# Float32r products for the routed experts, weights split beside the mamba loop, and shared blocks four and four

## What was changed

It does the following:

- Each routed product becomes three float32r products (high by high, high by low, low by high). The activations are split in the loop: ScalarE copies the transposed rows out of PSUM as the high part, VectorE subtracts that for the low part (`x_low`, `h_low`).
- The routed weights are split one expert per mamba block: loaded, copied by ScalarE, subtracted by GpSimd, and both parts stored off the chip; they are loaded back during routing.
- The residual rows are stored off the chip in the mamba loop and loaded back in tiles for the final stage.
- Four shared blocks run beside routing and four after the loop (before: five and three), with a new order of the final tiles (`SEQ`).
- Three gathers at the end that no tile needed are dropped (75 before, 72 after), and the loop's look-ahead is arranged anew.
- In the final stage the row sums come from the mixing instruction's accumulator and the sums of squares from ScalarE, in place of VectorE's `bn_stats`; the last addition moves from GpSimd to VectorE.

```diff
+    x1_dram = nc.dram_tensor("residual", (TOK, DM), F32, kind="Internal").ap()
+    w12x_dram = nc.dram_tensor("w12_parts", (2, P, KD, NE * 2 * EI), F32, kind="Internal").ap()
+    w3x_dram = nc.dram_tensor("w3_parts", (2, EK, 2 * NE, DM), F32, kind="Internal").ap()
...
-        hb = he_sh[:].rearrange("p a t -> p (a t)")
-        xsT = hb[:, 0:2 * DM].rearrange("p (a k t) -> p a k t", a=2, k=KD)
-        heT = hb[0:EK, 2 * DM:4 * DM].rearrange("p (a k t) -> p a k t", a=2, k=2)
...
-        HB = 5
+        w3_hi = sb("w3_hi", [EK, 2 * NE, DM], F32R)
...
-        for n in (1, 2, 3, 4, 0):
+        for n in (3, 2, 1, 0):
             fr[n] = turned(halved, n)
...
-        SEQ = [0, 1, 2, 10, 11, 3, 12, 13, 4, 5, 14, 15, 6, 7, 8, 9]
+        SEQ = [0, 1, 8, 9, 2, 10, 11, 3, 12, 13, 4, 5, 14, 15, 6, 7]
...
+            def load_parts(e):
+
+                sp.dma_start(wp_lo[0:EK, 0:W3C].bitcast(F32).rearrange("p (k n) -> p k n", k=2),
+                             w3_d[:, 2 * e:2 * e + 2, :]).then_inc(s_wp, 16)
...
+            def store_parts(e):
+
+                sp.wait_ge(wpl_ready, 2 * e + 2)
+                for h, part in ((0, wp_hi), (1, wp_lo)):
+                    sp.dma_start(w3x_dram[h, :, 2 * e:2 * e + 2, :],
+                                 part[0:EK, 0:W3C].bitcast(F32).rearrange("p (k n) -> p k n", k=2)).then_inc(s_wps, 16)
+                    sp.dma_start(w12x_dram[h, :, :, e * 2 * EI:(e + 1) * 2 * EI],
+                                 part[:, W3C:].bitcast(F32).rearrange("p (k n) -> p k n", k=KD)).then_inc(s_wps, 16)
+
+            def store_x1(i):
+
+                sp.wait_ge(x1_ready, (i + 1) * CH)
+                sp.dma_start(x1_d[:, i * CH:(i + 1) * CH, :], xa[:, i * CH:(i + 1) * CH, :]).then_inc(s_x1, 16)
...
+            store_x1(NB - 1)
 
...
-            sp.dma_start(w3_s[:], w3[SI:, :].rearrange("(k p) n -> p k n", p=EK)).then_inc(s_w3, 16)
+
+            sp.wait_ge(s_wps, 64 * NB)
+            sp.wait_ge(flo_ready, 2 * NB)
+            sp.dma_start(w12_r[:, 1, 1, :].bitcast(F32), w12x_dram[1, :, 1, :]).then_inc(s_w12, 16)
+            sp.dma_start(w3_lo[:].bitcast(F32), w3x_dram[1]).then_inc(s_w12, 16)
+            sp.dma_start(w3_hi[:].bitcast(F32), w3x_dram[0]).then_inc(s_w12, 16)
 
             for q in range(HB):
-                if q == 3:
-                    sp.wait_ge(h2_done, 3 * 4)
-                    sp.dma_start(w12_s[:], w12_d[:, :, SH:]).then_inc(s_w12, 16)
+                if q >= 1:
+                    sp.wait_ge(h2_done, 3 * (q + 1))
...
@@ -713,43 +773,56 @@
             halves(3, 1)
             halves(3, 2)
             inverse(2)
-            halves(4, 0)
             down(3)
-            halves(4, 1)
-            halves(4, 2)
             inverse(3)
-            down(4)
...
+            def parts3(bk, parts):
+
+                for k, (a, a_lo, b, b_lo) in enumerate(parts):
+                    pe.matmul(bk, a, b, start=(k == 0), stop=False)
+                    pe.matmul(bk, a, b_lo, start=False, stop=False)
+                    mm = pe.matmul(bk, a_lo, b, start=False, stop=(k == len(parts) - 1))
+                return mm
+
+            def first(e, n, q):
+
+                pe.wait_ge(xlo_ready, n + 1)
+                cols = bass.ds(e * (2 * EI), 2 * EI)
+                x_ = xsT[:, q % 2]
+                parts3(W[q % 2][:, 0:2 * EI], [(x_[:, 0, k * P:(k + 1) * P], x_[:, 1, k * P:(k + 1) * P],
...
+            def second(e, a):
+
+                h_ = heT[:, a]
+                w3e = lambda t, k: t[:, bass.ds(e * 2 + k, 1), :].rearrange("p s d -> p (s d)")
+                parts3(YO[a][:, 0:DM], [(h_[:, 0, k * P:(k + 1) * P], h_[:, 1, k * P:(k + 1) * P],
+                                         w3e(w3_hi, k), w3e(w3_lo, k)) for k in range(2)]).then_inc(ry_done, 1)
...
-                    e = es[q]
-                    if q + 3 < 8:
-                        e3 = es[q + 3] = expert_of(n + 3)
+                    if not last or q + 3 < 8:
+                        if q + 3 < 8:
+                            es[q + 3] = expert_of(n + 3)
+                        else:
+                            pe.reg_load(held[q + 3 - 8], eid[0:1, bass.ds(n + 3, 1)])
+                            es[q + 3] = held_value(q + 3 - 8)
+                    if not last or q + 4 < 8:
+                        pe.wait_ge(s_g[(q + 4) % XL], j * 16 + 16 * ((q + 4) // XL + 1))
+                        turn_x(n + 4, (q + 4) % XL)
...
-                    mm.then_inc(ry_done, 1)
-                    pe.wait_ge(xt_ready, n + 4)
-                    pe.wait_ge(he_ready, n + 2)
-                    eid_first(e3, q + 3)
-            pe.wait_ge(he_ready, SJ + 2)
-            pe.wait_ge(het_ready, SJ + 1)
+                    second(es[q], q % 2)
+                    if not last or q + 3 < 8:
+                        pe.wait_ge(he_ready, n + 2)
+                        first(es[q + 3], n + 3, q + 3)
+
+            with pe.Fori(0, SJ // 8 - 1) as j:
...
+            def x_low(n, a):
+
+                dve.wait_ge(xt_ready, n + 1)
+                dve.tensor_tensor(xsT[:, a, 1, :], I[:, 0:DM], xsT[:, a, 0, :].bitcast(F32), ALU.subtract).then_inc(xlo_ready, 1)
+
+            def h_low(n, a):
+
+                dve.wait_ge(het_ready, n + 1)
+                dve.tensor_tensor(heT[:, a, 1, :], X[a][0:EK, 0:2 * P], heT[:, a, 0, :].bitcast(F32), ALU.subtract).then_inc(hlo_ready, 1)
+
...
                 for q in range(4):
                     n = j * 4 + q
-                    dve.wait_ge(het_done, n + 1)
-                    gate(q % 2, n + 3)
+                    if not last or q + 2 < 4:
+                        dve.wait_ge(het_done, n + 1)
+                        gate(n + 2, q % 2)
+                    if not last:
+                        x_low(n + 4, q % 2)
+                    if not last or q + 1 < 4:
+                        h_low(n + 1, (q + 1) % 2)
                     dve.wait_ge(ry_done, n + 1)
                     if begun:
                         dve.wait_ge(s_sc[q], j * 16)
                     dve.tensor_copy(ob[:, q, :], YO[q % 2][:, 0:DM]).then_inc(y_used, 1)
...
+                    dve.scalar_tensor_tensor(acc[:, q, :], yl[:, k, DM:], cw[:, 1, t:t + 1], acc[:, q, :],
+                                             ALU.mult, ALU.add, accum_out=sm5[:, q:q + 1]).then_inc(mixed, 1)
+
+            def last_adds(g):
+
+                dve.wait_ge(s_xr[g % 2], 64 * (g // 2 + 1))
+                for s in range(g * CH, (g + 1) * CH):
+                    dve.wait_ge(nrm_ready, s + 1)
+                    dve.tensor_tensor(acc[:, s % AL, :], acc[:, s % AL, :], xr[:, s % YL, :], ALU.add).then_inc(out_ready, 1)
+
...
-            mix(0)
+            mix(1)
+            mix(2)
             gate_sh(5, 1)
             gate_sh(5, 2)
-            mix(1)
+            mix(3)
+            last_adds(0)
             gate_sh(6, 0)
...
+                act.activation(wp_hi[:, 2 * DM:], wp_lo[:, 2 * DM:].bitcast(F32), ACT.Copy).then_inc(wph_ready, 1)
 
...
+            def square(s):
+
+                act.wait_ge(mixed, s + 1)
+                act.activation(yl[:, s % YL, 0:DM], acc[:, s % AL, :], ACT.Square, accum_out=sq5[:, s % AL:s % AL + 1]).then_inc(sq_done, 1)
...
+                                   ALU.subtract).then_inc(wpl_ready, 1)
+                pool.tensor_tensor(wp_lo[:, 2 * DM:], wp_lo[:, 2 * DM:].bitcast(F32), wp_hi[:, 2 * DM:].bitcast(F32),
+                                   ALU.subtract).then_inc(wpl_ready, 1)
 
                 def finish(c):
...
 
-                pool.indirect_dma_start(xl[:, n % XL, :], None, xn_dram, column(gidx, min(n, SJ - 1))).then_inc(s_g[n % XL], 16)
...
             for n in range(SJ):
-                if n + XL < SJ + 3:
+                if n + XL < SJ:
...
-                r5g, m5 = r5[:, g % 2], mv5[:, g * CH % YL:g * CH % YL + CH, :]
-                pool.wait_ge(mv_done, CH * (g + 1))
-                if g >= 2:
-                    pool.wait_ge(nrm_ready, CH * (g - 1))
-                e5.link(pool.tensor_scalar(r5g[:, 0, :], m5[:, :, 1], EPS, 1.0, ALU.add, ALU.mult))
...
-            def last_adds(g):
-
-                for s in range(g * CH, (g + 1) * CH):
-                    t = late_tile(s)
-                    pool.wait_ge(nrm_ready, s + 1)
-                    pool.tensor_tensor(xa[:, t, :], xa[:, t, :], acc[:, s % YL, :], ALU.add).then_inc(out_ready, 1)
```

More of the change, by code:

```diff
@@ L31 @@
 SH = 2 * SI + NE
-XL, YL = 8, 8
+XL, YL, AL = 8, 8, 12
 KT1 = 16
@@ L109, in build, with under @@
         at = [2 * KD * sum(SPLIT[:q]) for q in range(len(SPLIT) + 1)]
+        def under(names):
+            made = {}
+            with ExitStack() as scope:
+                for name, shape, dt in names:
+                    made[name] = scope.enter_context(nc.sbuf_tensor(name, shape, dt))
+            return made
+        XA = under([("xa", [P, NT, DM], F32), ("wp_hi", [P, 2 * DM + KD * 2 * EI], F32R)])
+        xa, wp_hi = XA["xa"], XA["wp_hi"]
```

(253 more changed lines are left out.)

94 lines of the change are left out of this document (53 added, 41 removed).

## The computation

```python
x = x + _layernorm(attn(_layernorm(x)))     # mamba2 scan, 8 heads of 64, state 64, plus a gelu MLP of 1024
x = x + _layernorm(ffn(_layernorm(x)))
# ffn:
logits = xf @ gate_w.T                      # 8 experts
topk_p, topk_i = jax.lax.top_k(softmax(logits), 2)
comb = (one_hot(topk_i, 8) * topk_p[..., None]).sum(axis=1)
h = silu(einsum('nc,eic->eni', xf, w1)) * einsum('nc,eic->eni', xf, w2)     # routed, inner width 176
eo = einsum('eni,eci->enc', h, w3)
y = einsum('enc,ne->nc', eo, comb)
sh = silu(xf @ sw1.T) * (xf @ sw2.T) @ sw3.T                                # shared, inner width 352
return y + sh
```

## Where the time went without the edit

| what | value |
|---|---|
| time, median of 3 (lowest to highest) | 993.34 us (991.17 to 994.22) |
| the profiled execution: time, span | 990.82 us, 989.0 us |
| TensorE busy, share of the span | 910.7 us, 92% |
| VectorE, ScalarE, GpSimd busy | 629.9, 365.7, 502.9 us |
| chain that ended last, by engine | PE 82%, DVE 11%, ACT 3% |
| granted TensorE clock | 0.981 of full speed |

### Its profile

The page is one execution under the profiler, slowest core; times in us unless marked ns, Lnnn a source line. Parts: engine busy times, 40 slices in busy tenths (PEclk is TensorE's granted clock), DMA queues, the critical chain, the costliest instruction groups (busy, mean ns, idle before and its releaser), DMA issues.

```text
span 989.0 us, 13786 instructions
## 1 busy us (share of the span) xinstructions
PE 910.7 (92%) x4568; PEld 691.1 (70%) x4569; DVE 629.9 (64%) x1335; ACT 365.7 (37%) x777; POOL 502.9 (51%) x639
## 2 busy tenths in 40 slices
PE   3899999999999999999999999699979999999960
PEld 2668768768768768768767767578857777777750
DVE  5577777777777777777776767679522332333695
ACT  2622622622622622632532532371123333333232
POOL 1257257257257257257257247301347777777366
PEclk9999999999999999999999999899999999999995
DMA  8200000000000000000000011151322223323684
GB/s 268 86 1 1 1 1 1 1 1 1 1 1 1 1 1 1 1 1 1 1 1 1 1 30 37 59 149 43 149 86 102 101 102 102 104 101 101 232 250 151
DMA packets 36789, 56.13 MB, mean 57 GB/s; under 512 B 4647, under 2 KB 27015, under 8 KB 36479
## 3 DMA queue, kind: packets, MB, share of 16 engines
q1 hardware_dynamic: 26843, 31.98, 10.1%
q0 software_dynamic: 7056, 19.28, 5.9%
q10 hardware_dynamic: 2836, 4.18, 1.2%
HBM read 34.98 MB, written 20.45 MB: 56 GB/s over the span
## 4 chain that ended last, share of the span: by engine, by line
PE 82%; DVE 11%; ACT 3%; DMA 1%; issue 1%; POOL 1%; SPq 0%; POOLq 0%; DVEq 0%
PE W L725 9%; PE W L452 8%; PE W L453 6%; PE W L454 6%; PE Y L567 6%; PE W L590 6%; PE O L590 5%; PE Y L778 3%; PE O L778 3%; PE I L547 3%; PE O L439 3%; PE W L439 3%; PE X L445 2%; PE X L532 2%; ACT ynT L1296 2%; DVE acc L1205 2%
## 5 line engine op out<-in xcount | busy, mean ns | idle before, releaser
L926 DVE TENSOR_TENSOR_SCAN mid<-X,ident 128x512 f32<-128x512 f32 x64 | 78.3, 1224 | 48.8 <-PE X L532 48.8
L725 PE MATMUL W<-w_s,he_sh 128*128 x300 | 101.4, 460 | 1.7 <-ACT he_sh L1382 1.7
L1524 POOL DMA_INDIRECT xl<-normed_x,gidx x75 | 73.8, 984 | 31.6 <-issue 20.4
L1538 POOL DMA_INDIRECT routed_y<-ob,sidx x72 | 71.3, 991 | 27.0 <-issue 19.2
L1163 DVE TENSOR_TENSOR he_sh<-he_sh,W 128x176 f32<-128x176 f32 x74 | 25.0, 338 | 87.9 <-ACT he_sh L1373 84.3
L452 PE MATMUL W<-split_h,split_w 128*128 128x512 f32 x176 | 77.2, 438 | 3.3 <-ACT split_h L1261 3.3
L1483 POOL TENSOR_TENSOR S<-S,dec 128x512 f32<-128x512 f32 x32 | 33.3, 1041 | 77.4 <-PE I L547 77.4
L725 PEld LDWEIGHTS W<-w_s,he_sh 128*128 128x128 f32 x300 | 56.6, 190 | 22.2 <-issue 2.4
L1303 ACT ACTIVATE ygn<-yg 128x512 f32<-128x512 f32 x32 | 20.2, 631 | 139.1 <-POOL yg L1493 139.1
L453 PE MATMUL W<-split_h,split_w 128*128 128x512 f32 x176 | 69.9, 397 | 0.0
L454 PE MATMUL W<-split_h,split_w 128*128 128x512 f32 x176 | 69.2, 393 | 0.0
(11 more groups left out here) (280 smaller groups left out, 2251.8 us busy)
## 6 DMA issues: line engine op xcount, KB each, us to landing
yl<-routed_y SPq DMA_DIRECT2D x32, 256.0 KB, 3.6
xa<-x SPq DMA_DIRECT2D x8, 512.0 KB, 3.6
out<-xa SPq DMA_DIRECT2D x32, 128.0 KB, 3.2
w_s<-w SPq DMA_DIRECT2D x1, 2816.0 KB, 9.7
shared_y<-yst SPq DMA_DIRECT2D x10, 256.0 KB, 2.1
sl<-shared_y SPq DMA_DIRECT2D x20, 128.0 KB, 3.8
normed_x<-v SPq DMA_DIRECT2D x4, 512.0 KB, 2.9
normed_x<-hs_sh SPq DMA_DIRECT2D x4, 512.0 KB, 2.8
```

The costliest lines, as they stand in the source:

```text
L725: mm = pe.matmul(bk[:, 0:w], xT[:, k, :], w12_s[:, k, cols], start=(k == 0), stop=(k == KD - 1))
L926: dve.tensor_tensor_scan(L[:, h, :], X[(h + 1) % 2][:, :], ident4[:, :, :].rearrange("p c t -> p (c t)"), 0.0, ALU.mult, ALU.add).then_inc ...
L1524: pool.indirect_dma_start(xl[:, n % XL, :], None, xn_dram, column(gidx, min(n, SJ - 1))).then_inc(s_g[n % XL], 16)
L1538: pool.indirect_dma_start(yr_dram, column(sidx, n), ob[:, n % 4, :], None).then_inc(s_sc[n % 4], 16)
```

## Forecast, written ahead of the run

GpSimd's two indirect transfers were taken to bound the routed loop, and VectorE, GpSimd and DMA queues the final mixing. 993.3 - 7 - 4 - 3 + 4 = 983 us; likeliest 980 us for more room on the fast side, range 962 to 996 us.

## Measured

Slower: a run takes 3.2% more time than it did.

The changed kernel takes 1024.61 us (1023.01 to 1026.5, four runs) against 993.73 us before (991.17 to 994.22, four runs). It is slower, ratio 1.0324 (95% interval 1.0299 to 1.0348), where 980 us in a range of 962 to 996 us was forecast.

The account below looks back on a forecast made before the run.

Parts of the forecast that it names:

- the routed loop, held by GpSimd's transfers, would keep its period with cheaper products: Routed loop: GpSimd's gather and scatter take 2.58 us per tile against TensorE's 2.48, so the period stays about 2.58 us.
- Taking three gathers away: GpSimd's gathers: three fewer, each 0.97 plus 0.30 us, save about 4 us.
- splitting weights in the mamba loop would cost 4 us: Mamba loop: GpSimd and ScalarE split weights in an 8.04 us gap, not wholly free; 0.5 us per block, 4 us in all.
- the routed loop would start 7 us earlier: Before the routed loop: one shared block leaves, so the last one-hot product and the gathers behind it move up about 7 us.
- the fourth shared block would fit beside the final mixing and the final stage get 3 us shorter: Final stage, 71 us: the block fits where TensorE idles for the last 29 us; VectorE loses statistics, 3 us off.
- this move on the fast side: Final stage: the tail's chain may shorten further with GpSimd off the additions, so 980 us was likeliest rather than 983.
- The strongest way to a slower kernel: Eight mamba blocks' state updates each held up 2 us, costing 16 us, extra loads cancelling the end's gain: 998 us; slower 0.12.

## Afterwards

### Why the prediction was wrong

The forecast was 980 us, and the kernel took 1024.61 us against 993.73 before. Its four steps in turn:

- **That the routed loop, held by GpSimd's transfers, would keep its period with cheaper products: right.** GpSimd's gather (0.97 us) and scatter (0.99 us), each with 0.30 us of issue, made 2.57 to 2.58 us per tile before and after. TensorE's float32r products only left it idle: 35.91 of 40 us busy between 800 and 840 us, 40.00 before. Taking three gathers away was put at 4 us; the loop from first to last scatter went from 177.96 to 173.06 us, 4.9 us. It was close, though: before, eight tiles of TensorE took 20.05 us (799.16 to 819.21), 2.51 us per tile, and the last two scatters waited for it (through VectorE's copies) and not for GpSimd.
- **That splitting weights in the mamba loop would cost 4 us: right.** The same VectorE instruction at the loop's end starts at 623.14 instead of 619.64 us, 3.5 us later, and the lag grows by 0.5 to 0.8 us from block to block. In one block of the changed kernel's chain one sees ScalarE's copies (1.3 us) and GpSimd's two subtractions (2.9 us) directly ahead of the state update.
- **That the routed loop would start 7 us earlier: wrong, it started 0.3 us earlier** (first scatter at 739.39 against 739.67 us). The last one-hot product did not depend on TensorE's shared block alone. It needs tables from VectorE and GpSimd: the last GpSimd table ran from 716.79 to 720.08 us in the changed kernel, and the product followed at 720.22 us (720.57 before). VectorE started the last set of tables at 713.16 us against 707.99 us, 5.2 us later, of which 3.5 us came from the mamba loop. So leaving out the block gained some 5.5 us (the product had started 5.7 us behind its last table before, 0.1 us after), and the tables' later start took 5.2 us of it back. The step that failed was to let this product wait for TensorE alone.
- **That the fourth shared block would fit beside the final mixing and the final stage get 3 us shorter: wrong, and this decides the result.** The stage grew from 71.4 to 108.8 us, 37.4 us. The step that failed was to count busy and idle time (TensorE idle for the last 29 us, statistics taken off VectorE) and not to follow the order of waits. The work did shrink, VectorE was busy for 48.6 us there after 54.4 before; the waits grew. With the residual off the chip, the finished rows are stored from the accumulator, so its 12 slots come free only when stores have landed. The store of a tile stood in one queue behind the load that waits for ScalarE's square of the tile eight later, the squares stood behind a silu for a TensorE product, and TensorE waited for VectorE, which waited for the stores. VectorE stood still for 8.66 and 17.80 us on these stores, 34.9 us in all; before, it waited for no store.

The main cause of the slowdown is this ring. With each store placed behind the square of the tile four later instead of eight, and nothing else changed, the kernel took 1000.09 us instead of 1024.61 us; with an accumulator of 16 slots instead of 12 it took 1002.22 us; with both 997.32 us, 27.3 us less than the changed kernel. Moving one silu behind four squares on ScalarE, and nothing else, gave 1014.63 us (one run).

The residual loads as a cause are small. Leaving out 24 of them (3 MB) with the ring in place gave 1017.44 us (one run), and with the ring loosened 996.15 against 997.32 us.

Some 4.6 us over the 992.67 us measured for before beside them remain with both cures, and the final stage itself is still 9.7 us longer (81.1 against 71.4 us). With the cures TensorE's last product ends 61.9 us after the last scatter, against 41.5 us before, and 19.2 us are left behind it, against 29.9 us. An estimate from the products' rows puts one shared block at some 12.1 us (5 groups of 6 products at 0.23 us, two halves of the down product at 2.6 us). The other 8 us are for the most part longer waits of TensorE for VectorE's gates (9.6 us against 3.8) and products at a lower clock. The longest of these waits, 6.2 us, ends behind one of the last additions, which the change moved from GpSimd to VectorE: it waited 4.19 us for ScalarE's normed rows, and the gates stood behind it. The prediction had counted this move on the fast side. So the fourth block likely no longer fits beside the mixing, but neither its share nor that of the moved additions was tried by itself, and this rest stays open.

The strongest way to a slower kernel that the prediction named, 2 us of delay in each of eight mamba blocks, did not happen; the mamba loop lost 3.5 us in all.

The Trainium skill, "DMA: Bandwidth & Descriptors", section "Anatomy of one DMA — SWDGE (gpsimd) path", says that "DMA engines do not wait on semaphores" and that any such wait is done by the issuing sequencer before it dispatches. The trace agrees: four stores whose data was ready by 946.75 us were issued from 970.10 us on, because their queue stood at a load's wait until 969.26 us.

### What to carry to other kernels

When a change makes a buffer's release depend on a store, draw the whole ring of who waits for whom through every in-order queue, the DMA queue among them, and count how many tiles it holds; free engine time says nothing about it. In a queue that mixes loads and stores, a store should stand only as far back as its data needs, since every load ahead of it lends it its own wait. Before counting a gain from TensorE work taken away, look for what else the next product waits for: here other engines had the tables ready only just in time.

### What the runs showed of the hardware

- A stall costs TensorE more than its own length. The 12 products of half a down projection took 2.76 us at full clock (start to modelled end); behind 11.89 us of idle time they took 5.49 us, and behind 16.62 us 4.86 us. The granted clock was 1.00 from 921 to 927 us, 0.50 from 958.4 to 963.8 us, the stretch of the first of these, and 0.57 from 987.6 to 992.4 us; twice the time is what the lower of the two levels, 1.2 against 2.4 GHz, makes of it. TensorE's timeline in the changed kernel:

```profile
922.09 2.76 PE L728 MATMUL O<-w_sh,he_sh 128*128 128x256 f32 x12
...
958.45 5.49 PE L728 MATMUL O<-w_sh,he_sh 128*128 128x256 f32 x12 [11.89 <-DVE he_sh L1127]
...
987.61 4.86 PE L728 MATMUL O<-w_sh,he_sh 128*128 128x256 f32 x12 [16.62 <-DVE he_sh L1127]
```

- GpSimd's indirect transfers did not slow down beside a busier VectorE. VectorE's busy time in the routed loop rose from 12.19 to 21.94 of 40 us (800 to 840 us), and the transfers stayed at 0.97 and 0.99 us. The Trainium skill, "GPSIMD Engine Reference", section "Specifications", names contention with VectorE instructions that have two SBUF inputs or run in a two-port mode; VectorE's added subtractions have one input in PSUM and one in SBUF, and beside them the trace shows no contention. What the kinds that the section names would do, no run here shows.
- In this queue 16 transfers in a row (four tiles, each with two loads, a store and a residual load) were issued from 969.26 to 976.82 us, 7.6 us, one every 0.475 us, and four stores of 128 KB on the chain landed 3.45 to 3.87 us after the start of their issue. So one turn of the ring holds some 7.6 us of issue plus the landing.
